# Fourier stage of a spectral mixer: filler matmuls moved and cut, value projections put among the Fourier products, one tap product moved from GpSimd to VectorE

### Which function is being tuned?

```python
def _ln_c(v, eps=1e-06):                 # over the channels
    m = jnp.mean(v, axis=1, keepdims=True)
    s = jnp.var(v, axis=1, keepdims=True)
    return (v - m) / jnp.sqrt(s + eps)

def _freq_filter(x_chw, filter_type):    # per channel, x = _ln_c(input)
    a = jnp.abs(x)
    mn = a.min(axis=(1, 2), keepdims=True)
    ptp = a.max(axis=(1, 2), keepdims=True) - mn
    q = jnp.floor(255.0 * (a - mn) / ptp)
    f = jnp.fft.fftshift(jnp.fft.fft2(q), axes=(-2, -1))
    m = zeros; m[crow - dr:crow + dr, ccol - dc:ccol + dc] = 1.0   # a few low frequencies
    return jnp.abs(jnp.fft.ifft2(jnp.fft.ifftshift(f * m, axes=(-2, -1))))

fuse_Query = _conv1x1(FQ, Wq, bq)        # FQ: the filtered image
Fuse_Q_mask = jnp.max(fuse_Query.reshape(B * H, C * W), axis=0, keepdims=True)
mask = (mask_KQ @ Fuse_Q_mask).reshape(B, C, H, W)
fuse_Value = _conv1x1(fuse, Wv, bv)
x = x + fuse_Value + fuse_Value * mask

# later, second block: depthwise 3x3 convolutions, here products with tap matrices
u = relu(bn(dwconv(h, conv_w[0], conv_b[0]), ...))     # v, Dx, Dy likewise, then 10 steps
```

### Which lines change?

TensorE gets 32 fillers ahead of the first transposition (as soon as the identity is there) and 2 after each of its groups; 28 fillers behind it become 20. Ahead of the wait for `coefb` one value projection is left of two and 4 fillers go; in the loop over the groups the filler after group 1 is replaced by the second value projection and that after group 2 goes. The last tap product, 128 x 1792 elements, leaves GpSimd's list behind the split of `b2` and is done by VectorE in two halves of 128 x 896: one ahead of the wait for the Fourier coefficients, one right behind `coefb`.

```diff
--- before.py
+++ after.py
@@ -357,7 +357,6 @@
             tap_matrices(0, 1, ident[:, half(0)], cstlo)
             split_weights(0)
             bf16_part(b2b[:, :, :], b2[:, :, :], K9 * E, 1)
-            tap_matrices(1, 1, ident[:, half(1)], cstlo)
             for g in range(G):
                 pool.wait_ge(mul_ready, g + 1)
                 nc.gpsimd.tensor_tensor(flat(X[:, gtile(g), :]), flat(X[:, gtile(g), :]), value[:, gcol(g)],
@@ -648,6 +647,13 @@
                     dve.wait_ge(chi_ready, G * l + g + 1)
                     tt(clo[:, gcol(g)], CT[:, gcol(g)], chi[:, gcol(g)].bitcast(f32), SUB).then_inc(clo_ready, 1)
 
+            def last_taps(k):
+                n = PETAPS
+                one, lows = ident[:, half(1)], cstlo[:, 2 * PETAPS + n * k:2 * PETAPS + n * (k + 1)].bitcast(f32)
+                out = taps[:, 1, 1].rearrange("p t (j m) -> p (t j) m", j=2)[:, n * k:n * (k + 1)]
+                tt(out, one.unsqueeze(1).to_broadcast([P, n, HC]), lows.unsqueeze(2).to_broadcast([P, n, HC]),
+                   MUL).then_inc(taps_ready, 1)
+
             def bf16_part(out, src, n, col):
                 for k in range(BP - 1):
                     link(nc.vector.tensor_copy(cpartb[0:n], src))
@@ -795,9 +801,12 @@
             link(tt(bbi, bnt[:, 5, :], bb, ADD))
             ts(bsc[:, 0:2], bsc[:, 0:2], 0.5 * DT, None, MUL)
             ts(bbi[:, 0:2], bbi[:, 0:2], 0.5 * DT, None, MUL).then_inc(bn_ready, 1)
+            dve.wait_ge(parts_ready, 1)
+            last_taps(0)
             dve.wait_ge(ld_bias, 16 * 3)
             dve.wait_ge(coef_done, 1)
             bf16_part(coefb[:, :], B[2][0:K9 * F7, 0:C], K9 * F7, 2).then_inc(coef_ready, 1)
+            last_taps(1)
             for g in range(G + 2):
                 if g < G:
                     dve.wait_ge(sq_ready, g + 1)
@@ -981,8 +990,7 @@
                     group_to_ch(li, g)
                     if li in (1, 3) and g >= 1:
                         logits(li // 2, g - 1)
-                    if li >= 1:
-                        keep_warm(1)
+                    keep_warm(1 if li else 2)
                 if li in (1, 3):
                     logits(li // 2, G - 1).then_inc(logit_done, 1)
 
@@ -1080,10 +1088,11 @@
                 return last
 
             pe.wait_ge(ld_id, 16)
+            keep_warm(32)
             to_ch(0)
             pe.wait_ge(ld_a, 16 * 3)
             pe.wait_ge(ld_syn, 16 * 2)
-            keep_warm(28)
+            keep_warm(20)
             for g in range(G + 1):
                 if g < G:
                     if g >= 2:
@@ -1102,9 +1111,7 @@
                                         start=(t == 0 and k == 0), stop=(t == T - 1 and k == BP - 1))
             last.then_inc(coef_done, 1)
             pe.wait_ge(parts_ready, 1)
-            for g in range(2):
-                project(g, CT, wvT, 1, VBANK[g]).then_inc(v_done, 1)
-            keep_warm(4)
+            project(0, CT, wvT, 1, VBANK[0]).then_inc(v_done, 1)
             pe.wait_ge(coef_ready, 1)
             for g in range(G + 2):
                 if g < G:
@@ -1113,8 +1120,8 @@
                     mmul(B[4 + g % 2][:, 0:GN], coefb[:, :], syn[:, 0, gcol(g)], start=True, stop=True)
                     mmul(B[6 + g % 2][:, 0:GN], coefb[:, :], syn[:, 1, gcol(g)], start=True,
                          stop=True).then_inc(syn_done, 1)
-                    if g in (1, 2):
-                        keep_warm(4, 3)
+                    if g == 1:
+                        project(1, CT, wvT, 1, VBANK[1]).then_inc(v_done, 1)
                 if g >= 2:
                     q = g - 2
                     if q >= 2:
@@ -1158,7 +1165,7 @@
                 for h in range(2):
                     convolve(2 * (g % 2) + h, g, h, TAPS, XT[g // 2]).then_inc(xtap_done, 1)
 
-            pe.wait_ge(taps_ready, 4)
+            pe.wait_ge(taps_ready, 5)
             for r in range(3):
                 last = convolve(4, 0, 0, 0, TAPS, range(3 * r, 3 * r + 3))
                 if r < 2:
```

### What did one profiled run look like?

One profiled execution on the slowest core, in us unless ns is written; L12 is line 12 of the kernel. 1 busy time (PEld: TensorE's weight loads), 2 busy tenths in 40 slices (PEclk: granted clock), 3 DMA queues, 4 the chain that ended last, 5 costly groups with the idle time before them and its releaser, 6 DMA issues.

```text
span 438.2 us, 5833 instructions
## 1 busy us (share of the span) xinstructions
PE 409.4 (93%) x2056; PEld 307.2 (70%) x2056; DVE 341.7 (78%) x592; ACT 217.0 (50%) x524; POOL 137.2 (31%) x147
## 2 busy tenths in 40 slices
PE   0799998999999999998999999999999998999996
PEld 0686886677766899997756666666666696677763
DVE  4954888554666999996999999999999788554553
ACT  1635158577652999662123322332223268577660
POOL 5608821255640000001133233323332501155550
PEclk9999999999999999999999999999999999999999
DMA  8500005000002000002577797777967605000001
GB/s 246 139 1 1 1 1 109 1 0 1 0 1 98 0 1 0 1 0 51 107 129 134 135 166 142 129 128 139 178 118 133 111 1 110 0 0 20 24 19 48
DMA packets 14415, 28.79 MB, mean 66 GB/s; under 512 B 1892, under 2 KB 6959, under 8 KB 14071
## 3 DMA queue, kind: packets, MB, share of 16 engines
q0 software_dynamic: 7776, 22.02, 27.7%
q1 hardware_dynamic: 6092, 6.24, 4.9%
q10 hardware_dynamic: 522, 0.21, 0.2%
HBM read 5.26 MB, written 1.18 MB: 15 GB/s over the span
## 4 chain that ended last, share of the span: by engine, by line
PE 73%; DVE 13%; ACT 7%; DMA 3%; issue 2%; POOL 1%; SPq 0%; ACTq 0%; DVEq 0%
PE B L1187 21%; PE B L1144 10%; PE B L961 6%; PE B L964 5%; PE B L966 5%; PE B L965 5%; PE B L1033 4%; DVE prod L909 3%; PE B L1011 3%; DMA prod<-prod 2%; PE B L1195 2%; PE B L1194 2%; PE B L976 2%; PE B L1079 1%; PE B L1050 1%
## 5 line engine op out<-in xcount | busy, mean ns | idle before, releaser
L1187 PE MATMUL B<-prod,ident 128*128 128x384 f32 x240 | 85.0, 492 | 2.1 <-DVE prod L909 1.8
L368 POOL DMA_DIRECT2D prod<-prod x40 | 33.9, 852 | 150.2 <-DVE prod L909 141.0
L309 POOL TENSOR_TENSOR hlo<-hs,hhi 128x460 fp32r<-128x460 f32 (+1 forms) x44 | 52.4, 1190 | 69.8 <-ACT hhi L456 69.8
L724 DVE TENSOR_TENSOR hs<-hg,B 128x460 f32<-128x460 f32 (+1 forms) x80 | 49.1, 631 | 26.7 <-PE B L1011 26.5
L450 ACT ACTIVATE hg<-B,b 128x460 f32<-128x460 f32 (+1 forms) x80 | 51.3, 645 | 32.6 <-PE B L966 28.6
L1187 PEld LDWEIGHTS B<-prod,ident 128*128 128x128 f32 x240 | 43.8, 189 | 33.2 <-DVE prod L909 8.2
L1144 PE MATMUL B<-fstack,taps 128*128 128x384 f32 x288 | 52.9, 344 | 0.0
L1144 PEld LDWEIGHTS B<-fstack,taps 128*128 128x128 f32 x288 | 52.0, 188 | 0.0
L909 DVE TENSOR_TENSOR prod<-hA,stepc 128x2304 f32<-128x2304 f32 (+1 forms) x20 | 42.5, 2156 | 4.9 <-issue 3.8
L961 PE MATMUL B<-ident 128*128 128x128 f32 x336 | 44.7, 286 | 0.9 <-POOL X L363 0.9
L909 DVE TENSOR_TENSOR prod<-hB,stepc 128x2304 f32<-128x2304 f32 (+1 forms) x20 | 42.5, 2156 | 1.5 <-ACT hB L585 0.7
(11 more groups left out here) (188 smaller groups left out, 762.9 us busy)
## 6 DMA issues: line engine op xcount, KB each, us to landing
prod<-prod POOLq DMA_DIRECT2D x40, 384.0 KB, 4.4
XN<-XN POOLq DMA_DIRECT2D x10, 384.0 KB, 4.5
X<-XN POOLq DMA_DIRECT2D x4, 576.0 KB, 6.4
wraw<-w_in SPq DMA_DIRECT2D x2, 1024.0 KB, 9.1
X<-x_in SPq DMA_DIRECT2D x6, 192.0 KB, 5.2
dft<-dft_in SPq DMA_DIRECT2D x1, 850.5 KB
out<-X SPq DMA_DIRECT2D x3, 256.0 KB, 2.3
syn<-syn_in SPq DMA_DIRECT2D x1, 567.0 KB
```

The lines of the kernel that those rows point to most:

```text
L309: nc.gpsimd.tensor_tensor(hlo[:, u % 4, 0:w], hs[:, u % 4, 0:w], hhi[:, u % 4, 0:w].bitcast(f32), SUB).then_inc(m["lo_pool"], 1)
L724: tt(hs[:, u % 4, 0:w], hg[:, u % AHEAD, 0:w], sbank(u)[:, 0:w], MUL).then_inc(m["hs_ready"], 1)
L1187: ins = mmul(B[g][:, 0:GN], ident[:, :], pslot(c, k)[:, h:h + GN], start=False, stop=last)
```

### What were the times without the change?

| | |
|---|---|
| median of 3 runs | 438.64 us (437.99 to 440.38) |
| the profiled execution | 439.96 us, span 438.2 us |
| granted TensorE clock | 1.00 in every stretch up to 68 us |
| PE / DVE / ACT / POOL busy, share of the span | 93% / 78% / 50% / 31% |
| identity in memory, first user starts | 4.53 us |
| first transposition of a normalised group | 11.81 us |
| first quantised group ends (22.53 + 0.35) | 22.88 us |
| last quantised group ends | 25.78 us |
| first transposition of a quantised group | 26.27 us |
| last Fourier product ends (30.74 + 1.33) | 32.07 us |
| first magnitude (`magn`) ends (37.26 + 0.52) | 37.78 us |

### Faster or slower?

The kernel now needs 0.87% less time.

The changed kernel takes 434.95 us (median of 8 runs, 433.89 to 437.69), the kernel before 438.94 us (8 runs); the ratio is 0.9913 with a 95% interval of 0.9892 to 0.9934. Ratios and intervals here leave out single slow runs, those over 1.5% above the fastest of their kernel, while the medians given are of all runs. Its profiled execution took 437.64 us with a span of 435.8 us and a mean granted clock of 0.987; before it was 1.0.

The account below looks back on a forecast made before the run. It took TensorE's program order to set the first mixer's time, running filler while input lies ready. Gains of 2.7 + 1.4 + 0.9 + 1.0 = 6.0 us, all on the chain, gave 432.6 us, range 430.8 to 435.4.

Parts of the forecast that it names:

- Filler ahead of `coefb`: First mixer: coefficients ready at 33.73 us, but value projection and filler run to 35.22 us; 1.4 us gained.
- Filler in the loop: Loop over groups: filler after group 2 runs to 38.79 us, first magnitude ready at 37.78 us; 0.9 us gained.
- Small maxima behind GpSimd's tap product: VectorE's first small maximum, 1.71 us against its twin's 0.21, seems to wait for GpSimd's product; up to 1.5, counted 1.0.
- the forecast's allowance: Small maxima: 1.0 us counted of up to 1.5, since GpSimd's smaller operations now reach into the tap product's place.
- the term for the filler ahead of the Fourier products: First mixer: Fourier products start 3.4 us late; 22 fillers left behind the last transposition end near 23.4 us; gain 2.7 us.
- the delay would be hidden: Early stage: 32 fillers in a wait from 4.53 to 11.81 us may end about 1 us late, mostly hidden.
- The two risks named: TensorE slow through Fourier and query products, and the half product waiting 3 us for GpSimd; together 441 us.

### Why was the prediction right, and where it was too high?

- **Direction and place held, one term was less than half.** The forecast was a gain of 6.0 us to 432.6 us, all of it on the chain of the first mixer. Measured were 434.95 us against 438.94, so 4.0 us: inside the range given, near its slow end. The main cause of the gain is the stretch behind the Fourier coefficients (from the end of `coefb` to the first transposition of the second normalisation), which became 3.3 us shorter, 23.55 us instead of 26.85. It took both TensorE's filler out of the way and GpSimd's last tap product gone: with only that product put back on GpSimd, the kernel took 440.54 us, and with only that product taken away from the kernel before it took 437.99 against 439.25 us.
- **Filler ahead of `coefb`, forecast 1.4 us.** From the coefficients ready to the first product with them it was 1.42 us and is 0.06: 1.36 us.
- **Filler in the loop, forecast 0.9 us.** From that product to the last maximum 12.70 us became 11.81: 0.89 us.
- **Small maxima behind GpSimd's tap product, forecast 1.0 of at most 1.5 us.** 2.43 us became 1.38: 1.05 us. The reading that VectorE waits there is shown by putting the tap product back on GpSimd: the second maximum took 3.57 us instead of 0.21, to the end of that product. With the tap product moved and nothing else changed, this stretch was 0.93 us, the whole 1.5 us less. The 0.45 us left over is the forecast's allowance: where GpSimd's smaller operations run beside the mask it takes 0.82 us, where they are over 0.38.
- **The step that failed is the size of the term for the filler ahead of the Fourier products.** The forecast said: "The 32 early fillers ... may end about 1 us late, which the wait behind them mostly hides. Gain here 2.7 us." Measured from the first normalised tile, the term was 1.3 us between the two profiles and 1.2 us in time with these edits alone (438.04 against 439.25 us). What failed is that the delay would be hidden. The early fillers took 9.21 us and ended at 13.8 us, although ScalarE had begun the first normalised tile at 10.46 us. Before, the first transposition came 0.63 us behind that tile's start, now 3.18 us: 2.5 us late, not 1. The six groups follow one another from there, so the filler behind the last of them starts at 19.34 us instead of 18.23, with the input 0.7 us earlier. That block did take the 5.1 us that were forecast, but it ended at 24.4 us and not at 23.4. With 19 early fillers instead of 32 this stage was 2.4 us shorter than in the profile of before, and with none 2.8 us, which is about the forecast term (before, the stage varies by 1 us from profile to profile); the kernel took 433.05 and 434.48 us. So the 32 early fillers brought no gain that can be measured. This term is 1.4 of the 2.0 us by which the gain fell short.
- **Not in the forecast: two terms depend on a third.** It counted 1.4 and 0.9 us for filler gone behind the coefficients as if each stood by itself. Value projections in place of filler, alone, made the kernel slower (441.16 us against 439.33), since the second small maximum still waited for the tap product, and TensorE, early and idle for 2.94 us, fell to half its granted clock and took 7.15 us for filler that took 4.29. With the tap product gone from GpSimd as well, the earlier end of TensorE's work counts, and the wait ahead of the late filler is gone altogether. That these two terms came out at their size was luck as far as the forecast's reasoning goes, for all edits were made together. The three alone sum to -0.7 us, together they give -4.0.
- **The two risks named did not come.** The forecast feared that TensorE would fall to its slow rate in the Fourier products with less filler; its granted clock was 1.0 there and nine products with the basis took 0.69 us before and after. It also feared that VectorE's half tap product would wait 3 us for GpSimd's; the half took 1.08 us, and GpSimd's product took longer, 3.97 us instead of 3.19, off the chain.
- **Not foreseen: a lower granted clock behind the stage.** In 2 of 8 runs the changed kernel takes 437.6 to 437.7 us with a mean clock of 0.987; the profiled one shows 0.5 from about 59.6 to 69.8 us. The other six are at 433.89 to 435.34 us. Without those two the gain would be about 4.3 us instead of 4.0. The fall is not this change's alone: every variant had a run or more with such a low mean clock.

### What carries over to other kernels?

Before crediting an engine for starting earlier, look at what the consumer of its result waits for last: here a product on GpSimd set the end, and with it in place, the edit that is worth 2.3 us in the stage table of the changed kernel lost 1.8 us. Filler ahead of a wait is sized by when that wait ends, at the slow rate at which it starts; what runs past it delays everything behind, and here none at all was as good as 32. And work pulled forward on TensorE opens an idle gap later on, so look at the next filler block and at the granted clock there.

### What did the runs show of the hardware?

- A small VectorE operation with two SBUF inputs (128x48, 0.21 us by itself) is shown as 3.57 us when it comes up while GpSimd is at a cast and goes straight on to its product of 128x1792 elements with two SBUF operands. It did not get in between the two and ended 0.05 us behind the product. Reductions from PSUM beside GpSimd's operations are not lengthened (0.55 us throughout). The Trainium skill, page "GPSIMD Engine Reference", section "Specifications", lists the SBUF interfaces as shared with VectorE and names VectorE instructions with two SBUF inputs as what contends; the traces here agree. The other way round it holds as well: GpSimd's product grew from 3.19 to 3.97 us beside VectorE's half of 1.08 us.
- TensorE kept the granted clock through an idle gap of 0.92 us and lost it in one of 2.94 us, 36 instructions of filler then costing 7.15 us instead of 4.29. In a second profile with a gap of 2.95 us it was lost as well, and the same filler took 5.76 us.
- At the start of the kernel 64 instructions of filler took 9.21 us (7 in a microsecond at first, 11 later), while 44 took 5.08 us later on, though the profile's granted clock reads 1.0 in both stretches. The rate has to be read from the durations there.
- In some executions the granted clock falls to 0.5 for about 10 us, from about 60 us on in one profile and from about 64 us on in two, with TensorE busy throughout. The 37 runs of the kernel before that stood beside these experiments never had a mean below 0.997. A mean of 0.988 or less came in 2 of 8 runs of the changed kernel, 1 of 11 with the tap product alone and 1 of 10 with the early filler alone. Where the idle gap above lowers the mean as well, 0.984 or less came in 3 of 10 runs with the value projections alone and 4 of 10 with the tap product put back. With 19 early fillers and with none it was one run of four each, at 0.971 and some 9 us longer. The three profiles that show the fall are the changed kernel, the tap product alone and the tap product put back, so neither the early filler nor the tap product on VectorE is needed for it. No run here isolates what brings it about, so it stays open.
